# First expert layer of a two-layer transformer: norm, router and sort chunk by chunk, the work split anew over VectorE, ScalarE and GpSimd

## The chip, the cores and the metric

One Trainium2 chip, all 8 cores, one launch. Each core computes the first attention layer and the first expert layer for all 2048 tokens, and its own 256 tokens of the second attention and second expert layer. The metric is the device time in microseconds of the slowest core, the median of several runs. Cores 0 to 3 are one die, cores 4 to 7 the other.

## The reference

```python
x = layernorm(x + attention0(x))         # 2048 tokens of 128, windowed, 16 heads of 8
x = layernorm(x + experts0(x))
x = layernorm(x + attention1(x))         # causal, 16 heads of 64
x = layernorm(x + experts1(x))

def experts0(x):                         # 8 experts, hidden 512, top 2
    probs = softmax(x @ w_router)
    topk_w, topk_idx = top_k(probs, 2)   # weights are not renormalised
    h = gelu(x @ w1[i] + b1[i])          # for each chosen expert i
    out = h @ w2[i] + b2[i]
    return sum over the two chosen of topk_w * out
```

## The kernel before

A tile is 128 tokens, so there are T = 16 tiles; a chunk is TB = 4 tiles, NC = 4 chunks, which fill a PSUM bank of 512 columns when turned. Each `nc.Block()` gives every engine a program of its own, and the engines meet at its end. Inside a block only semaphores order them.

**End of `layer0_attention`.** The last head group's outputs come in four chunks. VectorE (step "output") divides, adds the residual (L734) and takes the statistics of a chunk with `norm_stats` (L131, L134). When all 16 tiles have statistics, ScalarE takes one square root (`norm_scalar`, L166), VectorE one reciprocal (L146) and normalises 13 tiles (L139), GpSimd the other 3; TensorE turns each tile (`norm_tensor`, L183) and ScalarE copies the four turned chunks to `xT` (L171). Then the block ends.

**`layer0_experts`, front.** SP stores x to `x_rows` in DRAM, then loads the pad rows and the next layer's weights. TensorE makes the router's logits of all tiles (L765). `Router.pick` on VectorE takes the peak of each token, the difference, waits for ScalarE's exponential, and from sum, reciprocal and product gets the probabilities; then the eight largest (L798) and their indices (L801) for each tile. Two products with the numbers of the experts give the one-hot `hot` (L1111). TensorE counts with two products (L989, L990). VectorE sorts the 32 x 128 pairs of token and choice into tiles of one expert each, with a chain of small operations (L1125 to L1144), and makes `ids` and the `marks` (L1151) in four pieces, with which 32 products (L993) find which token stands in which slot. From that come `source` (which row to gather, L1160), `owner` (which expert) and `target` (where to scatter). Meanwhile ScalarE rounds w2 (`w2_high`, high parts) and GpSimd subtracts (L961, low parts).

**Tile loop.** 39 tiles. GpSimd gathers 128 rows by an indirect DMA (L968), six tiles ahead; TensorE turns them (L1000), ScalarE and VectorE split them into high and low parts (`x_high`, `x_low`); the first-layer products (L1009 to L1012) need the expert mask `which` (L1169, from `mark(n)` on VectorE); ScalarE applies GELU (L1087), TensorE turns (L1019), ScalarE and VectorE split again (`high`, `low`), the second-layer products begin with L1026 and wait at the first tile for all eight parts of w2; VectorE adds the halves (`result`, L1196) and GpSimd scatters (L978) to `z_rows`.

**Tail.** SP reads `z_rows` back by chunks (L953). For each chunk VectorE adds both choices with their weights (L1213, L1217) and takes statistics; after the fourth chunk come square root, reciprocal, norm, turning and copies as at the end of the attention, and then the second layer.

Of the kernel before, what the change touches and what calls it, by code (L numbers as in the profile page):

```python
# [34 lines left out]
NORM_POOL = 3  # L35
# [78 lines left out]
class NormSems:  # L114


    def __init__(self, chip, tag):
# [4 lines left out]
        self.x, self.x_pool = chip.sem(f"{tag}_ln_x"), chip.sem(f"{tag}_ln_x_pool")  # L122
        self.xT_ps = chip.sem(f"{tag}_xT_ps")
        self.xT = chip.sem(f"{tag}_xT")
# [17 lines left out]
def norm_vector(chip, dve, ln):  # L142

    nc = chip.nc
    dve.wait_ge(ln.std, 1)
    nc.vector.reciprocal(chip.ln_rstd[:, :], chip.ln_std[:, :]).then_inc(ln.rstd, 1)  # L146
    dve.wait_ge(ln.rstd, 1)
    for t in range(T - NORM_POOL):
        norm_rows(chip, nc.vector, t).then_inc(ln.x, 1)
    dve.wait_ge(ln.x, T - NORM_POOL)  # L150


def norm_gpsimd(chip, pool, ln):

    nc = chip.nc
    pool.wait_ge(ln.rstd, 1)
    for t in range(T - NORM_POOL, T):
        norm_rows(chip, nc.gpsimd, t).then_inc(ln.x_pool, 1)
    pool.wait_ge(ln.x_pool, NORM_POOL)


def norm_scalar(chip, act, ln, transposed=True):

    nc = chip.nc
    act.wait_ge(ln.mv, T)
    nc.scalar.activation(chip.ln_std[:, :], chip.ln_mv[:, :, 1], ACT.Sqrt,  # L166
                         bias=chip.eps[:, 0:1]).then_inc(ln.std, 1)
    if transposed:
        for b in range(T // TB):
            act.wait_ge(ln.xT_ps, b + 1)  # L170
            nc.scalar.activation(chip.xT[:, b * BANK:(b + 1) * BANK], chip.ps[:, b, :],  # L171
                                 ACT.Copy).then_inc(ln.xT, 1)


def norm_tensor(chip, pe, ln):

    nc = chip.nc
    for t in range(T):
        if t < T - NORM_POOL:
            pe.wait_ge(ln.x, t + 1)  # L180
        else:
            pe.wait_ge(ln.x_pool, t + 1 - (T - NORM_POOL))
        last = nc.tensor.transpose(chip.ps[:, t // TB, t % TB * P:(t % TB + 1) * P],  # L183
                                   chip.x[:, t, :], chip.ident)
        if t % TB == TB - 1:
            last.then_inc(ln.xT_ps, 1)


def window(t):

    return max(t - 1, 0), min(t + 1, T - 1)

N0, K0, F0 = 8, 2, 512
FC0 = F0 // P
LOWER = P // 2
TILES0 = K0 * T + N0 - 1
TILE_COLS0 = TILES0 + 1
# [1684 lines left out]
```

## Time and profile before

| | us |
|---|---|
| median of 3 runs | 759.08 (758.55 to 776.34) |
| profiled execution, its own time | 757.43 |
| its span (slowest core, core 2) | 755.4 |
| spans of the cores | 729.1 to 755.4; median of cores 0 to 3 752.8, of 4 to 7 730.3 |
| busy: TensorE, VectorE, ScalarE, GpSimd | 614.0, 426.5, 328.8, 295.0 |

The profiled execution is one run, recorded by the hardware on every core; the span is from the first to the last instruction of a core, and the difference to its own time lies outside the instructions. Busy shares are averages over stages that have different limits. The stages on core 2: first attention to about 308, norm, router and sort to about 344, the tile loop to about 478, its tail to 504, the second layer from 508.

### The profile page before, as it was taken

To read this page: it belongs to the slowest core of one execution; us is meant where nothing else is said; L and a number is where in the kernel's file an instruction comes from. 1 tells how busy PE (TensorE), PEld (TensorE's weight loads), DVE (VectorE), ACT (ScalarE), POOL (GpSimd) and SP (SyncE) were. 2 spreads that over 40 slices of the span, in tenths; PEclk is the share of its full clock that TensorE was granted. 3 is DMA by queue.
4 is the path that set the end of the run, shared out by engine and by line. 5 is a ranking of instruction groups with operands and counts; after the bars stand their busy time and mean duration, and the time that the engine had idled before them with its cause. 6 is when DMAs were issued, how large, how long until landed. Compare 5 with 4: busy or idle time off the path is not lost. (4 is left out here: it accounts for less than half of the span.)

```text
span 755.4 us, 10981 instructions; the slowest of 8 cores (729.1 to 755.4 us)
## 1 busy us (share of the span) xinstructions
PE 614.0 (81%) x3453; PEld 422.9 (56%) x3464; DVE 426.5 (56%) x1271; ACT 328.8 (44%) x707; POOL 295.0 (39%) x338
## 2 busy tenths in 40 slices
PE   5696999989999986418888789326989999999796
PEld 2465655646666643307777677325545555556585
DVE  5069767966899934593443434467476655322323
ACT  2634568567655586504343333116122222232652
POOL 5000223322333367605655554220234465664251
PEclk9858899999999998557999999756699999999899
DMA  3202000200200600501111112409100000000000
GB/s 96 56 1 56 1 1 1 58 1 2 56 2 2 216 33 1 146 22 40 42 38 36 36 43 32 126 2 309 52 1 0 1 0 1 0 1 1 0 1 7
DMA packets 19961, 28.69 MB, mean 38 GB/s; under 512 B 2402, under 2 KB 14180, under 8 KB 19140
## 3 DMA queue, kind: packets, MB, share of 16 engines
q1 hardware_dynamic: 17412, 22.89, 10.9%
q0 software_dynamic: 2496, 5.12, 3.0%
q8 instruction: 30, 0.49, 0.3%
q14 instruction: 23, 0.19, 0.1%
HBM read 20.07 MB, written 3.74 MB: 32 GB/s over the span
## 5 line engine op out<-in xcount | busy, mean ns | idle before, releaser
L690 DVE CUSTOM_DVE_ANT_0 ps<-ps,const 128x384 f32<-128x384 f32 (+1 forms) x256 | 133.7, 564 | 33.6 <-PE ps L536 32.8
L645 ACT ACTIVATE a_probs<-ps 128x384 f32<-128x384 f32 (+1 forms) x256 | 110.2, 484 | 66.9 <-PE ps L554 66.1
L1453 POOL TENSOR_TENSOR a_total<-a_total,a_probs 128x512 f32<-128x512 f32 (+1 forms) x64 | 77.4, 1210 | 62.8 <-ACT a_probs L1583 62.4
L536 PE MATMUL ps<-a_k_own,a_q_st 128*128 128x384 f32 (+1 forms) x256 | 90.3, 380 | 9.0 <-DMA a_k_own<-a_k_st 4.7
L554 PE MATMUL ps<-a_q_st,a_k_own 128*128 128x384 f32 (+1 forms) x256 | 93.1, 385 | 5.1 <-DVE a_row_max L690 5.0
L1583 ACT ACTIVATE a_probs<-ps 128x512 f32<-128x512 f32 x72 | 41.3, 573 | 124.1 <-PE ps L1517 74.7
L474 POOL TENSOR_SCALAR_AFFINE_SELECT a_probs<-a_probs 128x512 f32<-128x512 f32 x60 | 40.1, 669 | 127.6 <-ACT a_probs L645 127.6
L1530 PE MATMUL ps<-a_probs,x 128*128 128x512 f32 (+1 forms) x144 | 71.1, 578 | 0.1
L1615 DVE TENSOR_REDUCE a_row_max<-ps 128x1 f32<-128x512 f32 (+3 forms) x80 | 47.6, 607 | 38.9 <-PE ps L1493 25.1
L554 PEld LDWEIGHTS ps<-a_q_st,a_k_own 128*128 128x128 f32 x256 | 47.5, 190 | 38.5 <-ACT a_probs L645 25.8
L1190 DVE TENSOR_TENSOR f_hT_lo<-ps,f_hT_hi 128x512 fp32r<-128x512 f32 x39 | 26.9, 691 | 72.8 <-ACT f_hT_hi L1093 52.9
L478 POOL TENSOR_SCALAR_AFFINE_SELECT a_probs<-a_probs 128x512 f32<-128x512 f32 x60 | 38.6, 644 | 72.1 <-ACT a_probs L645 72.1
L536 PEld LDWEIGHTS ps<-a_k_own,a_q_st 128*128 128x128 f32 x256 | 51.3, 205 | 21.6 <-ACT a_vT L615 7.1
L570 PE MATMUL ps<-a_probs,a_v_pv 128*32 128x256 f32 (+2 forms) x704 | 54.1, 404 | 5.7 <-POOL a_probs L478 3.3
L978 POOL DMA_INDIRECT z_rows<-f_out,f_target x39 | 38.4, 985 | 51.8 <-DVE f_out L1196 44.1
L1493 PE MATMUL ps<-a_x_hi,a_qk_hi 128*128 128x512 f32 (+3 forms) x80 | 46.1, 587 | 7.7 <-DVE a_row_max L1615 6.3
L968 POOL DMA_INDIRECT f_x_in<-x_rows,f_source x39 | 37.9, 971 | 30.1 <-DVE f_owner L1163 18.5
L1087 ACT ACTIVATE f_hid<-ps 128x512 f32<-128x512 f32 x39 | 23.4, 599 | 59.6 <-PE ps L1012 32.4
L890 PE MATMUL ps<-a_qk_hi,a_x_hi 128*128 128x512 f32 x72 | 47.3, 656 | 0.8 <-DVE a_shift L1628 0.8
L1635 DVE RECIPROCAL a_rec<-ps 128x512 f32<-128x512 f32 x8 | 26.9, 3358 | 35.9 <-PE ps L1538 35.9
L1030 PE MATMUL ps<-f_w,f_hT_hi 128*128 x156 | 28.8, 306 | 10.2 <-ACT f_hT_hi L1093 9.0
L690 DVE DVE_READ_ACCUMULATOR2_ANT a_row_max<- 128x1 f32 x256 | 35.9, 140 | 0.0
(271 smaller groups left out, 1284.9 us busy)
## 6 DMA issues: line engine op xcount, KB each, us to landing
f_w<-in_ffn SPq DMA_DIRECT2D x2, 3328.0 KB, 19.1
a_k_own<-a_k_st SPq DMA_DIRECT2D x16, 256.0 KB, 4.4
f_raw<-in_w SPq DMA_DIRECT2D x2, 2048.0 KB, 12.8
f_rows<-z_rows SPq DMA_DIRECT2D x8, 256.0 KB, 5.6
x<-in_x SPq DMA_DIRECT2D x4, 256.0 KB, 6.4
x_rows<-x SPq DMA_DIRECT2D x4, 256.0 KB, 3.7
f_x_in<-x_rows,f_source POOLq DMA_INDIRECT x39
z_rows<-f_out,f_target POOLq DMA_INDIRECT x39
```

Source lines behind the costliest of these rows:

```text
L474: nc.gpsimd.affine_select(out=pr[:, :, 0:P], in_=pr[:, :, 0:P], compare_op=ALU.is_gt, fill=0.0, base=0, pattern=[[0, G0], [1, P]], channel ...
L536: nc.tensor.matmul(bank[:, 0:(hi_t - lo + 1) * P], q_st[:, g % QB0, t * P:(t + 1) * P], k_own[:, b, a, lo * P:(hi_t + 1) * P], start=True, ...
L554: nc.tensor.matmul(ps[:, score_bank(u), (lo - kb + 1) * P:(hi_t - kb + 2) * P], k_own[:, b, a, kb * P:(kb + 1) * P], q_st[:, g % QB0, lo * ...
L570: last = nc.tensor.matmul(ps[quadrant(a), OUT_BANK + o % 2, u % TB * P:(v % TB + 1) * P], v_pv[:, b, kb, a, :], probs[:, (g * T + kb) % PB ...
L645: nc.scalar.activation(probs[:, (g * T + kb) % PB0, a, cols], ps[:, score_bank(u), cols], ACT.Exp, scale=SCALE0).then_inc(s_exp, 1)
L690: nc.vector.tensor_tensor_reduce(out=sc, in0=sc, in1=chip.const[:, CONST_MASK + (lo - t + 1) * P:CONST_MASK + (hi_t - t + 2) * P], scale=1 ...
L890: nc.tensor.matmul(out, w_hi, x_hi, start=start, stop=False, **kw)
L1453: nc.gpsimd.tensor_tensor(sums, sums, probs[:, u % NPB, lo:], ALU.add).then_inc(s_total, 1)
L1493: last = nc.tensor.matmul(ps[:, n % ROW_BANKS, 0:width], queries, x_hi[:, keys], start=True, stop=not diag)
L1530: nc.tensor.matmul(ps[:, MIX_BANK + m % 2, lo:], chip.x[:, kt, :], probs[:, n % NPB, lo:], start=kt == 0, stop=n == last_unit(m), skip_gro ...
L1583: nc.scalar.activation(probs[:, u % NPB, lo:], ps[:, SCORE_BANK + u % SCORE_BANKS, lo:], ACT.Exp, scale=SCALE1).then_inc(s_exp, 1)
L1615: nc.vector.reduce_max(row_max[:, t * HALVES1 + half, piece:piece + 1], ps[:, n % ROW_BANKS, 0:width], AX.X).then_inc(s_max, 1)
```

## The change

- **End of attention.** Tiles 0 to 7 get their square root on ScalarE ahead of its last copy, and reciprocal and bias (minus mean times reciprocal) on VectorE between outputs 2 and 3; ScalarE normalises them with one activation each (scale and bias from per-row operands). Turning and copying leave this block, and so do the norms of tiles 8 to 15.
- **Start of the experts.** TensorE turns and routes by chunks, while VectorE normalises tiles 8 to 13 and GpSimd 14 and 15. SP stores the first half of x at once and the second after its norm.
- **Picks.** Maxima and indices are taken from the logits, half by half. The differences to the peak go to ScalarE for exponentials of all logits and of the chosen two, and the gates are formed inside the tile loop, at n = 3.
- **Marks.** VectorE makes two of four pieces; ScalarE makes two, as Relu(1 - Abs(slot number - slot)).
- **w2.** The eight subtractions for the low parts go from GpSimd to VectorE, between the first steps of the tile loop.
- **GELU table.** A GELU of one column is placed ahead of the loop.
- **Tail.** Each chunk gets its own square root, reciprocal and bias; ScalarE normalises its four tiles; TensorE turns and ScalarE copies it while VectorE goes on.

```diff
 # layer0_attention, ScalarE
+                        if (g, n) == (NG0 - 1, TB - 1):
+                            act.wait_ge(ln.mv, HALF0)
+                            nc.scalar.activation(chip.ln_std[:, 0:HALF0], chip.ln_mv[:, 0:HALF0, 1], ACT.Sqrt, bias=chip.eps[:, 0:1]).then_inc(ln.std, 1)
-                norm_scalar(chip, act, ln)
+                act.wait_ge(ln.rstd, 2)
+                for t in range(HALF0):
+                    nc.scalar.activation(chip.x[:, t, :], chip.y[:, t, :], ACT.Identity, scale=chip.ln_rstd[:, t:t + 1], bias=ln.bias[:, t:t + 1]).then_inc(ln.x, 1)
+                act.wait_ge(ln.x, HALF0)
 # VectorE
-                norm_vector(chip, dve, ln)
+                            if n == TB // 2:
+                                dve.wait_ge(ln.std, 1)
+                                nc.vector.reciprocal(chip.ln_rstd[:, 0:HALF0], chip.ln_std[:, 0:HALF0]).then_inc(ln.rstd, 1)
+                                dve.wait_ge(ln.rstd, 1)
+                                nc.vector.scalar_tensor_tensor(out=ln.bias[:, :], in0=chip.ln_mv[:, 0:HALF0, 0], scalar=-1.0, in1=chip.ln_rstd[:, 0:HALF0],
+                                                               op0=ALU.mult, op1=ALU.mult).then_inc(ln.rstd, 1)
 # layer0_experts, SP
+                sp.dma_start(stored[:, 0:EARLY, :], chip.x[:, 0:EARLY, :]).then_inc(s_stored, 16)
+                sp.wait_ge(s_x, T - EARLY - POOLED)
+                sp.wait_ge(s_x_pool, POOLED)
+                sp.dma_start(stored[:, EARLY:T, :], chip.x[:, EARLY:T, :]).then_inc(s_stored, 16)
 # GpSimd
-                for e in range(N0):
-                    pool.wait_ge(s_w2_hi, e + 1)
-                    nc.gpsimd.tensor_tensor(w2[:, e, :, 1, :], experts.raw2[:, e, :, :], w2[:, e, :, 0, :].bitcast(F32), ALU.subtract).then_inc(s_w2_lo, 1)
+                pool.wait_ge(s_rstd, 1)
+                for t in range(T - POOLED, T):
+                    norm_rows(chip, nc.gpsimd, t).then_inc(s_x_pool, 1)
 # TensorE
+                turned(0, None)
+                turned(1, None)
+                pe.wait_ge(experts.s_small, 48)
+                routed(0)
+                turned(2, normed)
+                routed(1)
+                turned(3, normed)
+                routed(2)
+                routed(3)
...
-                norm_tensor(chip, pe, ln)
+                for c in range(NC):
+                    turned(c, lambda t: pe.wait_ge(s_x, T - EARLY - POOLED + t + 1))
 # ScalarE
+                nc.scalar.activation(chip.ln_std[:, EARLY:T], chip.ln_mv[:, EARLY:T, 1], ACT.Sqrt, bias=chip.eps[:, 0:1]).then_inc(s_std, 1)
+                copied(0)
+                copied(1)
...
+                act.wait_ge(s_less, 2)
+                nc.scalar.activation(less[:, :, :], less[:, :, :], ACT.Exp).then_inc(s_exp, 1)
+                nc.scalar.activation(chosen[:, :, :], chosen[:, :, :], ACT.Exp).then_inc(s_exp, 1)
+                act.wait_ge(s_part, 1)
+                for piece in range(HALF_PIECES, PIECES0):
+                    for j in range(piece * PER, (piece + 1) * PER):
+                        last = nc.scalar.activation(marks[:, j, :], slot_numbers[:, :], ACT.Abs, bias=away_slot[:, j:j + 1])
+                    last.then_inc(s_mark_act, 1)
+                    act.wait_ge(s_mark_act, 2 * (piece - HALF_PIECES) + 1)
+                    of = slice(piece * PER, (piece + 1) * PER)
+                    nc.scalar.activation(marks[:, of, :], marks[:, of, :], ACT.Relu, bias=1.0, scale=-1.0).then_inc(s_mark_act, 1)
...
+                nc.scalar.activation(n_bias[:, 0:1], chip.eps[:, 0:1], ACT.Gelu_apprx_tanh).then_inc(s_const, 1)
...
-                norm_scalar(chip, act, ln)
+                for c in range(NC):
+                    tiles_of = slice(c * TB, (c + 1) * TB)
+                    act.wait_ge(s_mv, (c + 1) * TB)
+                    nc.scalar.activation(chip.ln_std[:, tiles_of], chip.ln_mv[:, tiles_of, 1], ACT.Sqrt, bias=chip.eps[:, 0:1]).then_inc(s_std, 1)
+                    act.wait_ge(s_rstd, c + 2)
+                    for t in range(c * TB, (c + 1) * TB):
+                        nc.scalar.activation(chip.x[:, t, :], chip.y[:, t, :], ACT.Identity, scale=chip.ln_rstd[:, t:t + 1], bias=n_bias[:, t:t + 1]).then_inc(s_x, 1)
+                    if c:
+                        copied(NC + c - 1)
+                copied(NC + NC - 1)
 # VectorE
-                then, _ = router.pick(dve)
+                dve.wait_ge(s_std, 1)
+                nc.vector.reciprocal(chip.ln_rstd[:, EARLY:T], chip.ln_std[:, EARLY:T]).then_inc(s_rstd, 1)
+                dve.wait_ge(s_rstd, 1)
+                for t in range(EARLY, T - POOLED):
+                    norm_rows(chip, nc.vector, t).then_inc(s_x, 1)
+                pick(0, 2)
+                pick(2, 4)
...
+                low_w2(0)
+                x_low(0)
+                low_w2(1)
+                x_low(1)
...
+                low_w2(2)
+                low_w2(3)
                 for n in range(TILES0 + 2):
...
+                    if n < 2:
+                        low_w2(4 + 2 * n)
+                        low_w2(5 + 2 * n)
+                    if n == GATES_AT:
+                        dve.wait_ge(s_exp, 2)
+                        done(nc.vector.reduce_sum(total[:, :], less[:, :, :], AX.X))
+                        done(nc.vector.reciprocal(rec[:, :], total[:, :]))
+                        done(nc.vector.tensor_tensor(gates[:, :, :], chosen[:, :, :], rec[:, :].unsqueeze(2).to_broadcast([P, T, K0]), ALU.mult))
```

`turned(c)` is four transposes of chunk c, `routed(c)` its four router products, `copied(c)` ScalarE's copy of the turned chunk, `pick(c0, c1)` copies the logits of these chunks from PSUM and takes maxima and indices of their tiles. EARLY is 8, POOLED 2, HALF0 8.

## Rows read from the trace of the kernel before

**Rows 1.** Timeline of VectorE, end of attention: start us, us, line, operation [idle before].

```profile
286.71 1.66 DVE L734 TENSOR_TENSOR y<-y,x 128x512 f32<-128x512 f32 x1
...
299.50 0.36 DVE L134 BATCH_NORM_AGGREGATE ln_mv<-ln_stats 128x2 f32<-128x6 f32 x4
...
300.70 0.69 DVE L734 TENSOR_TENSOR y<-y,x 128x512 f32<-128x512 f32 x1
...
303.24 3.60 DVE L139 TENSOR_SCALAR x<-y,ln_mv,ln_rstd 128x128 f32<-128x128 f32 x13
```

**Rows 2.** Timeline of ScalarE, end of attention and start of the experts' block.

```profile
298.07 0.60 ACT L655 ACTIVATE a_oT<-ps 128x512 f32<-128x512 f32 x1 [3.85 <-PE ps L570]
298.68 1.28 ACT L166 ACT_TABLE_LOAD   x1
302.61 0.31 ACT L166 ACTIVATE ln_std<-ln_mv,eps 128x16 f32<-128x16 f32 x1 [2.65 <-DVE ln_mv L134]
...
308.05 0.60 ACT L171 ACTIVATE xT<-ps 128x512 f32<-128x512 f32 x1 [0.30 <-PE ps L183]
308.94 0.31 ACT L1066 ACTIVATE f_upper<-const 128x128 bf16<-128x128 f32 x1 [0.29 <-PEq L435]
309.15 0.29 ACT L1067 ACTIVATE f_ones<-const 128x128 bf16<-128x128 f32 x1
```

**Rows 3.** Timeline of TensorE, from the last attention outputs to the sort.

```profile
295.87 1.12 PE L592 MATMUL ps<-const,a_oT 128*128 128x128 f32 x4
...
298.81 0.63 PE L592 MATMUL ps<-const,a_oT 128*128 128x128 f32 x4 [0.81 <-ACT a_oT L655]
...
308.96 4.64 PE L765 MATMUL ps<-f_w_router,xT 128*128 128x8 f32 x32 [0.94 <-PEq L435]
322.85 0.37 PE L989 MATMUL ps<-f_hot,f_ones 128*128 128x256 bf16 x1 [9.25 <-DVE f_hot L1111]
...
336.40 0.45 PE L993 MATMUL ps<-f_ids,f_marks 128*128 128x40 f16 x8 [0.69 <-DVE f_marks L1151]
```

**Rows 4.** Timeline of VectorE, slot numbers and marks of the sort.

```profile
328.22 0.17 DVE L1143 TENSOR_SCALAR f_part_i<-f_slot_i 128x32 int32<-128x32 int32 x1
...
331.71 4.63 DVE L1151 TENSOR_TENSOR f_marks<-f_part,f_slot_numbers 128x1024 f16<-128x1024 f16 x4
```

**Rows 5.** The scatters, core 2 then core 5: ns min/median/max, first and last start us.

```profile
L978 POOL DMA_INDIRECT z_rows<-f_out,f_target x39: 963/987/1007, 352.5 to 477.2; - x39
...
L978 POOL DMA_INDIRECT z_rows<-f_out,f_target x39: 965/985/1007, 352.9 to 453.7; - x39
```

**Rows 6.** Timeline of VectorE in the tail of the experts' layer.

```profile
487.05 0.36 DVE L134 BATCH_NORM_AGGREGATE ln_mv<-ln_stats 128x2 f32<-128x6 f32 x4
488.24 1.14 DVE L1213 SCALAR_TENSOR_TENSOR y<-f_rows,f_top,x 128x128 f32<-128x128 f32 x4 [0.82 <-DMA f_rows<-z_rows]
...
497.77 0.36 DVE L134 BATCH_NORM_AGGREGATE ln_mv<-ln_stats 128x2 f32<-128x6 f32 x4
```

**Rows 7.** Timeline of ScalarE in the same tail.

```profile
502.70 1.12 ACT L171 ACTIVATE xT<-ps 128x512 f32<-128x512 f32 x2 [0.42 <-PE ps L183]
```

**Rows 8.** Timeline of VectorE, picks and one-hot.

```profile
317.63 1.19 DVE L798 MAX8 f_top<-f_rprobs 128x8 f32<-128x8 f32 x16
...
320.97 0.16 DVE L801 FIND_INDEX8 f_index<-f_top,f_rprobs 128x8 uint32<-128x8 f32 x1
...
321.43 1.27 DVE L1111 TENSOR_TENSOR f_hot<-const,f_index_f 128x128 bf16<-128x128 f32 x2
```

**Rows 9.** Timeline of GpSimd, end of attention.

```profile
286.51 1.31 POOL L269 TENSOR_TENSOR f_w_lo<-f_raw,f_w_hi 128x512 fp32r<-128x512 f32 x1
...
303.31 2.52 POOL L139 TENSOR_SCALAR x<-y,ln_mv,ln_rstd 128x128 f32<-128x128 f32 x3 [5.96 <-DVE ln_rstd L146]
```

**Rows 10.** Timeline of VectorE, third tile of the loop.

```profile
346.83 0.41 DVE L1169 TENSOR_SCALAR f_which<-const,f_mine 128x128 fp32r<-128x128 f32 x1
```

**Rows 11.** Timeline of TensorE, first second-layer product.

```profile
350.20 0.31 PE L1026 MATMUL ps<-f_b_tab,f_which 128*128 128x128 f32 x1
```

More of the change, by code:

```diff
@@ L990, in _, with turned @@
-                nc.tensor.matmul(ps[:, COUNT_BANK + 1, 0:N0 * PAIRS], upper[:, :], flat_hot, start=True, stop=True).then_inc(s_counted, 1)
-                for j in range(PAIRS):
-                    pe.wait_ge(s_mark, j // (PAIRS // PIECES) + 1)
-                    last = nc.tensor.matmul(ps[:, ID_BANK, 0:TILE_COLS0], marks[:, j, :], ids[:, j, :], start=j == 0, stop=j == PAIRS - 1)
-                last.then_inc(s_counted, 1)
+                def turned(c, done):
+                    for t in range(c * TB, (c + 1) * TB):
+                        if done is not None:
+                            done(t)
+                        last = nc.tensor.transpose(ps[:, c, t % TB * P:(t % TB + 1) * P], chip.x[:, t, :], chip.ident)
+                    last.then_inc(s_xT_ps, 1)
@@ new lines, in routed, with normed @@
+                def routed(c):
+                    pe.wait_ge(s_xT, c + 1)
+                    for t in range(c * TB, (c + 1) * TB):
+                        last = nc.tensor.matmul(ps[:, LOGIT_BANK + c, t % TB * N0:(t % TB + 1) * N0], chip.xT[:, t * P:(t + 1) * P], router_w[:, :],
+                                                start=True, stop=True)
+                    last.then_inc(s_logits, 1)
+                def normed(t):
+                    if t < T - POOLED:
+                        pe.wait_ge(s_x, t - EARLY + 1)
+                    else:
+                        pe.wait_ge(s_x_pool, t - (T - POOLED) + 1)
@@ new lines, in _ @@
+                nc.tensor.matmul(ps[:, COUNT_BANK + 1, 0:N0 * PAIRS0], upper[:, :], flat, start=True, stop=True).then_inc(s_counted, 1)
+                for piece in range(PIECES0):
+                    if piece < HALF_PIECES:
+                        pe.wait_ge(s_mark, piece + 1)
+                    else:
+                        pe.wait_ge(s_mark_act, 2 * (piece - HALF_PIECES) + 2)
+                    for j in range(piece * PER, (piece + 1) * PER):
+                        last = nc.tensor.matmul(ps[:, ID_BANK, 0:COLS0], marks[:, j, :], ids[:, j, :], start=j == 0, stop=j == PAIRS0 - 1)
@@ new lines, in _ @@
+                dve.wait_ge(s_std, 1)
[5 more added lines that the diff above has]
+                pick(2, 4)
+                numbers = chip.const[:, CONST_COUNT:CONST_COUNT + N0].unsqueeze(1).to_broadcast([P, T, N0])
+                for k in range(K0):
+                    last = nc.vector.tensor_tensor(hot[:, :, k, :].rearrange("p e t -> p t e"), numbers, index_f[:, :, k:k + 1].to_broadcast([P, T, N0]),
+                                                   ALU.is_equal)
@@ new lines, in _ @@
+                done(last)
+                assert steps[0] == HOT
+                wide = lambda n: top[:, :, 0:1].to_broadcast([P, T, n])
+                nc.vector.tensor_tensor(less[:, :, :], logits[:, :, :], wide(N0), ALU.subtract).then_inc(s_less, 1)
+                nc.vector.tensor_tensor(chosen[:, :, :], top[:, :, 0:K0], wide(K0), ALU.subtract).then_inc(s_less, 1)
+                wide = [P, N0, PAIRS0]
+                totals, before_me = (ps[:, COUNT_BANK + i, 0:N0 * PAIRS0] for i in range(2))
@@ L1153, in _ @@
-                flags = [P, TILE_COLS0, N0]
+                for piece in range(HALF_PIECES):
+                    shape, of = [P, PER, P], slice(piece * PER, (piece + 1) * PER)
+                    nc.vector.tensor_tensor(marks[:, of, :], part[:, 0, of].unsqueeze(2).to_broadcast(shape), slot_numbers[:, :].unsqueeze(1).to_broadcast(shape),
+                                            ALU.is_equal).then_inc(s_mark, 1)
+                flags = [P, COLS0, N0]
                 done(nc.vector.tensor_tensor(past[:, :, :], end[:, :].unsqueeze(1).to_broadcast(flags),
```

276 lines of the change are left out of this document (134 added, 142 removed).

## The prediction, made before the change was run

> **What bounds the kernel now.** I read the table of results first: the profiled execution took 757.43 us, the median is 759.08, the span 755.4, so 2.0 us lie outside the span; I make the sum against 757.43 and add the 1.65 us back for the median. A change of under about 2% (15 us) can't be told from none here. Then the timelines of each engine around the stretch that the change touches, since the busy shares are averages over unlike stages.
>
> Between the last attention group and the first expert tile the work is one chain. VectorE ends the last statistics at 302.57, just before ScalarE's square root [rows 1, 2]. It normalises tile by tile from 303.24 [rows 1], TensorE turns the tiles, ScalarE copies them until 308.65, and the next block starts 0.27 us later, at 308.92 [rows 2]. The router runs on TensorE to 313.60 [rows 3]. VectorE picks and sorts alone, and TensorE has its one count product at 322.85 after 9.25 us idle [rows 3]. The marks follow [rows 4], and the last identity product ends at 336.85 [rows 3], with the source list right behind it. Nothing else is due: every microsecond taken from this chain moves all that follows.
>
> The tile loop (39 tiles) is another matter. Its scatters run from 352.5 to 477.2 on core 2, which sets the time, and from 352.9 to 453.7 on core 5, with the same code [rows 5]. So on the slow die something else than the engines' own work paces it. The tail is VectorE's again: four chunks, then the norm, and ScalarE's last copy at 503.82 [rows 6, 7].
>
> **The end of attention.** VectorE gets a reciprocal and a small bias product between outputs 2 and 3, after 299.86 [rows 1]. I price them at 0.5 us with their waits (its small operations last about 0.2 us, as the shift at 328.22 [rows 4]), so its end goes to 303.1. The early square root and its table load lie in the 3.85 us in which ScalarE waits before its last copy at 298.07 [rows 2], and cost nothing; without that cover 1.6 us. ScalarE then normalises 8 tiles from 300.35. No row shows an activation with two per-row operands. Below: 128 columns without one start every 0.21 us [rows 2]. Above: the square root with one such operand takes 0.31 us for 16 columns, as long as a plain 128-column copy; by the 0.60 us of 512 columns a column is 0.76 ns, so 112 columns are 0.09 us and an operand costs about 0.1 [rows 2]. I take 0.41 for two and 0.31 for one, since that row is the nearest. 8 x 0.41 = 3.3, end 303.65, next block at 303.9. The old one began at 308.92.
>
> The Trainium skill (ScalarE: Activation LUTs, What ACT_TABLE_LOAD costs) prices each per-row operand at 93 ns. The estimate above from the rows agrees.
>
> **Norm, turning and router.** In the new block VectorE, with GpSimd beside it, normalises tiles 8 to 15 in the time in which TensorE already turns 0 to 7 and routes chunk 0. VectorE's thirteen took 3.60 us and GpSimd's three 2.52 [rows 1, 9], so six and two are done by about 306.1, before they are due. So this norm, 3.6 us of chain before, is hidden, and TensorE is the chain: 16 transposes at 0.16 (four in 0.63) to 0.28 (four in 1.12), I take 0.21, between them, 3.4 us; 16 router products in 4.64 as before [rows 3]. 303.9 + 8.0 = 311.9, where the logits were complete at 313.6. The ends are 311.2 and 313.1. ScalarE's copies of chunks (0.6 us each) fit between.
>
> **Picks.** Taken from logits, they lose the peak, difference, exponential, sum, reciprocal and product that stood ahead of the maxima (313.63 to 317.63 [rows 3, 8]). Half of the picks are made before the last logits come: chunks 0 and 1 are routed by 308.8 and picked by 311.1. After 311.9 remain copy 0.2, eight maxima 0.6 (sixteen took 1.19), eight indices 1.1 (after 318.8, the last of sixteen starting at 320.97), cast 0.2, and the two one-hot products 1.27 [rows 8]: 315.4. The one-hot was complete at 322.70. **Gain 7.3 us.** The differences for the gates go out in the 0.56 us in which VectorE waits for the count product: nothing added. If that cover is gone, 0.4. The store of tiles 8 to 15 now waits on SP for the norm, with the pad rows and the next layer's weights queued behind it; they start about 5 us sooner than before all the same, and the gathers want the store some 20 us later. Nothing is lost.
>
> A contention goes too: a VectorE sum of 512 columns took 1.66 us where 0.69 is usual [rows 1], when GpSimd ran a subtraction from 286.51 [rows 9]. GpSimd's eight w2 subtractions beside the old picks are now gone. The picks I priced are not among those slowed, so I add no gain. The Trainium skill (SBUF — State Buffer, Who interferes with whom) calls this an exclusive lock between the two engines; by it the product of probabilities before the maxima was slow too, and it is removed in any case.
>
> **Marks.** VectorE makes two pieces, 2.3 us in place of 4.63 from 331.71 [rows 4]. ScalarE makes the other two, from the slot numbers just after 328.4 [rows 4]: eight one-operand activations of 128 columns at 0.31 are 2.5, one Relu over 1024 columns 0.60 + 0.39 = 1.0, twice, with 0.1 of waits 7.1 us. Kept on the old clock, its last piece is ready at 328.6 + 7.1 = 335.7, TensorE's eight products take 0.45: 336.2, where it was 336.85 [rows 3]. VectorE's own pieces are done by 334.1, and ScalarE is idle before. **Gain 0.6.** With the plain 0.21 per activation it would be 1.4, VectorE then being last.
>
> **Start of the loop.** The w2 subtractions, 8 x 0.6 to 0.69 us by the 512-column sum at 300.70 [rows 1], are now VectorE's. Two lie in its waits for the first two gathers. Two follow the target list, ending at about 346.1 on the old clock, before the third tile's low part, which was just ahead of the mask at 346.83 [rows 10]. Two follow at n = 0 and push that mask to 348.1; TensorE wants it four products and four transposes ahead of 350.20 [rows 11], at about 348.4, so nothing. The last two come at n = 1, to 351.35, and TensorE's first second-layer product, at 350.20, waits for all eight: **cost 1.2**. On GpSimd the first scatter and the seventh gather wait for the target list, which comes later but before the sixth gather has been issued. The gates at n = 3 are three small operations, 0.7 us, ahead of mask 5; VectorE has about that idle in a tile, 0 to 0.5, I take 0. The GELU table, loaded ahead, was hidden before as well: 0.
>
> **Tail.** Each chunk now ends with square root, reciprocal and bias, about 0.75 us during which VectorE waits. For chunk 0 that is covered: it ends at 487.4, and chunk 1 started at 488.24 on its rows' arrival [rows 6, 7]. Chunks 1 and 2 push it by 1.5, so the last statistics end at 499.6 in place of 498.1. Then 0.8, four ScalarE norms at 0.41 (1.65), the last transpose 0.3, two copies, ScalarE's end about 503.1, before 502.70 + 1.12 = 503.8 [rows 6, 7]. **Gain 0.7**, from +0.3 lost to 1.5.
>
> **Sum.** 7.3 + 0.6 - 1.2 + 0.7 = 7.4 us. 757.43 - 7.4 = 750.0 for the profiled execution, 751.7 against the median. With the bounds of the terms 749 to 755.
>
> **The rivals.** (a) *The loop hides the slip, or runs a little shorter.* On the slow die the loop is longer by 24 us than on the other [rows 5], so TensorE's late first tile may vanish in its stalls: 8.6 us of gain, 750.5; should the stalls fall differently by 0.1 us a tile, 746.6. Range 743 to 750. For: the difference of the dies. Against: nothing in the loop's own code is changed.
> (b) *ScalarE's half of the marks is the new bound.* If Abs and Relu need a table each, four loads of 1.28 us [rows 2] lie in the piece chain, and the last mark comes 5 us later: 757. For: ScalarE loads a table for each of exponential, GELU and square root here. Against: copies after a square root need none [rows 2]. The Trainium skill (ScalarE: Activation LUTs, Rules for kernel authors) says to give relu to VectorE, up to about three times as fast. The Trainium skill (ScalarE: Activation LUTs, Table sets: the hidden batching unit) puts abs and relu in every set, which speaks against a reload. By the first rule the split is no gain; by the rows it is 0.6, and the sum would be 6.8 without it.
> (c) *Slower: the loop's pace on the slow die.* All of the gain lies in front of a loop of 39 tiles whose pace isn't set by its engines there. If the changed phase of gathers and scatters, or VectorE's extra work at its start, makes a tile 0.19 us longer the 7.4 us are gone; at 0.4 us, two thirds of what the dies differ by per tile, it ends at 767. Range 758 to 770. For: 24 us between dies with equal code. Against: the loop begins with the same six gathers.
> (d) *The front doesn't shorten*, since the block's start waits for something else than what I followed (instruction load, the drain of attention): 758.
>
> **Chances.** Forecast 0.58, (a) 0.18, (b) 0.07, (c) 0.11, (d) 0.06. The range leaves out (c) for the most part and the far end of (a): 744 to 758. Faster by over 2% (under 743.9) 0.04, slower by over 2% (over 774.3) 0.02, within 0.94.
>
> **What would show it.** The experts' block starts at about 304 after the attention; logits complete 8 us later; the one-hot is complete near 315.4, the last identity product ends near 329; ScalarE's marks end later than VectorE's; TensorE's first second-layer product waits for VectorE's w2 subtractions; chunks of the tail start 4.0 us apart in place of 3.3; no table load between Abs and Relu. I am wrong if the loop from first to last scatter differs from 124.7 us by over 5 on the slowest core, or if ScalarE's per-row activations start over 0.5 us apart.

## The result, and the profile after

| | before | after |
|---|---|---|
| median of the timed runs, interleaved on one chip (4 each) | 758.82 us | 747.08 us (746.20 to 748.59) |
| ratio after / before, 95% interval | | 0.9847 (0.9818 to 0.9877) |
| profiled execution | 757.43 us | 747.48 us |
| span of the slowest core | 755.4 us (core 2) | 745.7 us (core 3) |
| span, median of cores 0 to 3 / 4 to 7 | 752.8 / 730.3 us | 744.7 / 720.3 us |

The kernel is 1.5% faster: inside the range, with a gain of 11.7 us where 7.4 was forecast. In some executions the cores of one die run slower whatever the kernel (776.34 us in one of the four before); ratios leave such runs out, medians of times do not. The first reading is the span of each core of the changed kernel. All eight are shorter than before, where they were 746.3, 752.3, 755.4, 753.2, 732.1, 729.1, 731.2 and 729.4 us, so the gain is not one of a single die.

```profile
core: us from the first to the last instruction, mean granted TensorE clock
core 0: 744.6 us, clock 0.901
core 1: 744.8 us, clock 0.906
core 2: 741.7 us, clock 0.912
core 3: 745.7 us, clock 0.903
core 4: 722.5 us, clock 0.910
core 5: 719.9 us, clock 0.919
core 6: 720.6 us, clock 0.912
core 7: 719.2 us, clock 0.909
```

Next I cut the timelines of all eight cores at the same events in both kernels. The table is the median over the cores, in us.

| stretch | before | after | change | forecast |
|---|---|---|---|---|
| statistics of output 2 to the last statistics | 2.72 | 3.06 | +0.34 | +0.5 |
| to the logits complete | 12.28 | 11.25 | -1.0 | -2.2 (from core 2's 11.03) |
| to the one-hot | 8.44 | 3.64 | -4.8 | -5.6 (from core 2's 9.1) |
| to the last identity product | 14.15 | 13.48 | -0.67 | -0.6 |
| source list to the first loop product | 6.03 | 6.41 | +0.38 | 0 |
| to the first second-layer product | 6.45 | 7.30 | +0.85 | +1.2 |
| to the first scatter | 2.35 | 2.20 | -0.15 | 0 |
| last scatter to the tail's first addition | 7.52 | 7.58 | +0.07 | 0 |
| first addition to the last statistics | 13.15 | 14.95 | +1.8 | +1.5 |
| to ScalarE's last copy | 6.06 | 3.59 | -2.5 | -2.2 |
| last copy to the next block's first product | 4.08 | 0.30 | **-3.8** | 0 |

These changes of medians add up to -9.5. Taken as one sum for each core, from the last statistics of attention to the next layer's first product without the stretch from first to last scatter, it is 80.1 to 82.5 before (median 81.1) and 70.8 to 72.0 after (71.4): 9.7 us, or 9.3 with the 0.34 ahead of it. The profiled executions differ by 9.95. The timed difference was 11.7, 9.4 and 8.1 in three groups of runs (the last two are the controls below), so the sum accounts for the gain to within what these measurements can tell. Loop and unchanged stages are not in the sum, and on a single core they move by some us: the spans shrink by 1.7 (core 0) to 13.7 (core 2).

**The front.** TensorE of core 2 after the change, from the end of attention (columns as in [rows 3]):

```profile
302.18 1.94 PE L964 MATMUL ps<-const,x 128*128 128x128 f32 x8 [5.07 <-PEq L392]
304.05 1.84 PE L971 MATMUL ps<-f_w_router,xT 128*128 128x8 f32 x8
305.75 1.09 PE L964 MATMUL ps<-const,x 128*128 128x128 f32 x4
306.63 1.71 PE L971 MATMUL ps<-f_w_router,xT 128*128 128x8 f32 x8
...
309.09 3.42 PE L971 MATMUL ps<-f_w_router,xT 128*128 128x8 f32 x16
...
316.30 0.37 PE L993 MATMUL ps<-f_hot,f_ones 128*128 128x256 bf16 x1 [3.79 <-DVE f_hot L1180]
...
329.18 0.45 PE L1001 MATMUL ps<-f_ids,f_marks 128*128 128x40 f16 x8 [0.73 <-ACT f_marks L1102]
```

The 9.25 us of idle before the count product [rows 3] is 3.79. But the router's 16 products, recorded as 32 instructions, last 1.84 + 1.71 + 3.42 = 6.97 us where they lasted 4.64. The windows of core 2 (columns: stretch, length, busy us and instructions of PE, PEld, DVE, ACT and POOL, granted clock, DMA share, GB/s) show the clock; first before:

```profile
300.00:305.00 5.00, 1.36 (x5) 0.88 (x5) 4.45 (x20) 0.31 (x1) 1.69 (x3) 0.63 0.00 0
305.00:310.00 5.00, 4.05 (x23) 3.02 (x21) 1.84 (x8) 3.45 (x8) 1.20 (x4) 0.69 0.03 8
310.00:315.00 5.00, 3.60 (x24) 3.50 (x24) 0.71 (x4) 4.98 (x11) 4.95 (x5) 0.65 0.94 237
```

and the same core after:

```profile
300.00:305.00 5.00, 2.82 (x13) 2.55 (x13) 3.28 (x16) 3.40 (x9) 2.07 (x4) 0.57 0.36 106
305.00:310.00 5.00, 5.00 (x26) 5.00 (x26) 1.74 (x21) 1.27 (x3) 0.00 (x0) 0.50 0.70 188
```

TensorE is busy without a pause from 305 to 310, and all of it at 0.50, the level of 1.2 GHz. Before, the stretch had both levels on this core.

VectorE of core 2 after, from the norm to the last two w2 subtractions:

```profile
302.74 1.84 DVE L136 TENSOR_SCALAR x<-y,ln_mv,ln_rstd 128x128 f32<-128x128 f32 x6
...
312.77 0.64 DVE L1164 MAX8 f_top<-f_logits 128x8 f32<-128x8 f32 x8
...
314.88 1.27 DVE L1180 TENSOR_TENSOR f_hot<-const,f_index_f 128x128 bf16<-128x128 f32 x2
...
325.32 2.36 DVE L1218 TENSOR_TENSOR f_marks<-f_part,f_slot_numbers 128x1024 f16<-128x1024 f16 x2
...
343.05 1.28 DVE L1248 TENSOR_TENSOR f_w<-f_raw,f_w 128x512 fp32r<-128x512 f32 x2
```

and ScalarE of the same core:

```profile
298.52 3.19 ACT L616 ACTIVATE x<-y,a_ln_bias,ln_rstd 128x128 f32<-128x128 f32 x8 [2.19 <-DVE a_ln_bias L702]
...
322.17 2.44 ACT L1098 ACTIVATE f_marks<-f_slot_numbers,f_away_slot 128x128 f16<-128x128 f16 x8 [5.08 <-DVE f_away_slot L1210]
324.64 1.06 ACT L1102 ACTIVATE f_marks<-f_marks 128x1024 f16<-128x1024 f16 x1
...
328.07 1.06 ACT L1102 ACTIVATE f_marks<-f_marks 128x1024 f16<-128x1024 f16 x1
...
494.04 1.65 ACT L1138 ACTIVATE x<-y,f_n_bias,ln_rstd 128x128 f32<-128x128 f32 x4 [0.44 <-DVE f_n_bias L1309]
495.60 1.26 ACT L1076 ACTIVATE xT<-ps 128x512 f32<-128x512 f32 x2
```

VectorE's norms of tiles 8 to 13 are done at 304.58, long before the logits; after the last logits the eight maxima take 0.64 us and the one-hot is complete at 316.15. ScalarE's eight norms take 3.19 us (0.40 each; 0.41 forecast), the eight Abs 2.44 (0.30; 0.31 forecast), a Relu 1.06 (1.0 forecast). No table load stands between them. VectorE's marks end at 327.68 and ScalarE's at 329.13: ScalarE is last, and TensorE's final products wait for it.

**The end of the tail.** ScalarE's last copy ends at 495.60 + 1.26 = 496.86 after the change and at 503.82 before [rows 7]. GpSimd of core 2 before, at the same place (a "POOLq" releaser is GpSimd's own sequencer: nothing the profile shows held it):

```profile
498.86 2.51 POOL L139 TENSOR_SCALAR x<-y,ln_mv,ln_rstd 128x128 f32<-128x128 f32 x3 [20.68 <-DVE ln_rstd L146]
508.23 0.20 POOL L1440 MEMSET a_row_max<- 128x128 f32 x1 [6.85 <-POOLq L941]
```

and after:

```profile
471.62 0.97 POOL L954 DMA_INDIRECT z_rows<-f_out,f_target  x1 [0.31 <-issue]
497.12 0.20 POOL L1531 MEMSET a_row_max<- 128x128 f32 x1 [24.53 <-POOLq L914]
```

Before, the next layer starts 4.4 us after ScalarE's last copy, but 6.85 us after GpSimd's last norm, and it is exactly 6.85 on all eight cores. After, the last scatter is GpSimd's last instruction and the next layer starts 0.26 us behind ScalarE's copy. The prediction has no term for this gap.

### The profile page after: what moved, and what is told of

It is laid out like the page before. It is cut to its first block and busy times, and to the rows that moved or that the text cites. A ratio compares the mean times of both kernels' runs of the same rounds, so it can differ in the third digit from the quotient of the medians.

```text
span 745.7 us, 11028 instructions; the slowest of 8 cores (719.2 to 745.7 us)
## 1 busy us (share of the span) xinstructions
PE 613.7 (82%) x3464; PEld 420.7 (56%) x3464; DVE 425.6 (57%) x1270; ACT 346.7 (46%) x755; POOL 283.4 (38%) x326
## 5 line engine op out<-in xcount | busy, mean ns | idle before, releaser
L492 PEld LDWEIGHTS ps<-a_k_own,a_q_st 128*128 128x128 f32 x256 | 49.2, 197 | 23.3 <-ACT a_vT L570 7.5
L942 POOL DMA_INDIRECT f_x_in<-x_rows,f_source x39 | 39.5, 1013 | 37.0 <-DVE f_owner L1230 26.8
```

Of the source, the lines that this page charges most:

```text
L492: nc.tensor.matmul(bank[:, 0:(hi_t - lo + 1) * P], q_st[:, g % QB0, t * P:(t + 1) * P], k_own[:, b, a, lo * P:(hi_t + 1) * P], start=True, ...
```

## The experiments

The kernels were run in three groups of four, each with the kernel before beside it: experiments 1 to 4 on chip 0 (756.81 us, 19 runs), 5 to 8 on chip 1 (759.12, 11 runs), 9 to 12 on chip 0 (756.84, 18 runs). "Stretch sum" is the sum for each core told above (70.8 to 72.0 in the changed kernel). Where no cores are named, a stretch is the median over the eight. The letters A to E in the quoted expectations are theories on three matters: the gap at the end of the tail (1 to 3), the router's time (4 and 10), and the subtractions of w2 beside VectorE (7 and 9). Lines of code are shortened at "...".

**1. The kernel before, with GpSimd's norms of the tail given to VectorE.**

```diff
-                norm_gpsimd(chip, pool, ln)
...
-                norm_tensor(chip, pe, ln)
+                norm_tensor(chip, pe, ln, 0)
...
-                norm_vector(chip, dve, ln)
+                norm_vector(chip, dve, ln, 0)
```

> The kernel before, but in the tail of the experts' layer VectorE normalises all 16 tiles and GpSimd none. Theory A (GpSimd leaves a block in which it has issued indirect DMAs only 6.85 us after its last instruction, so its late norm held the end of the block): the gap from ScalarE's last copy of xT to the next block's first product falls from 4.1 us to 0.3, VectorE's three more tiles cost 0.8, together 3.1 to 3.4 us faster, 755.6. Theory B (the gap belongs to the step into the second layer's block, instruction fetch or branch): the gap stays at 4 us and the time is 0.8 us longer, 759.7.

Measured: 752.47 us, ratio 0.9941 (0.9926 to 0.9957). The gap from last copy to next block is 0.30 us. GpSimd of core 2:

```profile
467.42 0.97 POOL L978 DMA_INDIRECT z_rows<-f_out,f_target  x1 [0.31 <-issue]
493.63 0.20 POOL L1439 MEMSET a_row_max<- 128x128 f32 x1 [25.24 <-POOLq L941]
```

Theory A holds. Giving the old kernel's VectorE three norms more, with nothing else of the change, gains 4.3 us (756.81 to 752.47). The 0.8 us that the three norms were expected to cost did not show: last statistics to last copy is 6.02 for 6.06.

**2. The changed kernel, with one small memset by GpSimd after the tail's last norm.** The reverse of 1.

```diff
+                pool.wait_ge(s_x, T - EARLY - POOLED + T)
+                nc.gpsimd.memset(zeros[:, 0:1], 0.0).then_inc(s_x_pool, 1)
```

> The changed kernel with one GpSimd memset of one column that waits for the last normalised tile of the tail. Theory A: the next block begins 6.85 us after that memset, which is about 5.5 us later than in the changed kernel (gap from the last xT copy to the first product 5.8 us in place of 0.3), 752.6. Theory B: no change, 747.1.

Measured: 752.77 us, ratio 0.9948 (0.9920 to 0.9977). The gap is 5.73 us. GpSimd of core 2:

```profile
489.36 0.10 POOL L957 MEMSET f_zeros<- 128x1 f32 x1 [23.38 <-ACT x L1140]
496.16 0.21 POOL L1533 MEMSET a_row_max<- 128x128 f32 x1 [6.70 <-POOLq L914]
```

A memset of 0.10 us costs 5.4 us (5.73 for 0.30), since the block can't end until 6.70 us after it. What instruction comes last doesn't matter, only when.

**3. The kernel before, with the tail's norm in a block of its own**, in which GpSimd has norms but no indirect DMA.

```diff
-                norm_gpsimd(chip, pool, ln)
...
+        with nc.Block() as block:
+            @block.gpsimd
+            def _(pool):
+                norm_gpsimd(chip, pool, ln)
...
```

> The kernel before with its tail (adding, statistics, norm, turning, copies) in a block of its own; the reads of the rows are still issued in the first block. Theory A in its narrower form (the 6.85 us go with the indirect DMAs of the same block, not with a GpSimd norm): the first block ends 6.85 us after GpSimd's last scatter, about 1 us after the first rows have landed; the tail's block, with GpSimd's late norm in it, ends 0.3 us after the last copy; together about 3 us faster, 756. A wider form (any GpSimd compute makes a block's end late once indirect DMAs were used): the gap stays at 4.1 us and the split costs 1 us more, 760.

Measured: 754.99 us, ratio 0.9967 (0.9952 to 0.9982). GpSimd of core 2, second block:

```profile
494.35 2.52 POOL L139 TENSOR_SCALAR x<-y,ln_mv,ln_rstd 128x128 f32<-128x128 f32 x3 [21.80 <-DVE ln_rstd L146]
499.95 0.20 POOL L1453 MEMSET a_row_max<- 128x128 f32 x1 [3.08 <-POOLq L1207]
```

The same three norms are followed by the next layer 3.08 us later, and these 3.08 are ScalarE's, whose last copy ends at 499.68, 0.27 us ahead of it. So GpSimd needs 3.08 us or less to leave a block without indirect DMAs, and 6.70 to 6.85 to leave one with them. The first of the two blocks says nothing on this: SP's issues of the tail's rows held it to 480.0. That the scatters themselves have to drain isn't the reason: in the kernel before the last one starts at 477.2 [rows 5], over 20 us before the norms. The second block lacks more than the DMAs: GpSimd's subtractions and its loop of waits are gone from it too. But the attention's block has such work on GpSimd and no indirect DMA, and there the next block's first GpSimd instruction, at 308.92, comes 3.09 us behind the end of the three norms [rows 9]. The kernel as a whole gains 1.8 us and not the 3 expected: last scatter to first addition, with the extra end of a block in it, is 10.1 for 7.5.

**4. The changed kernel, with 16 transposes of the identity behind attention's last product**, to keep TensorE busy until the block starts. This asks why the router takes 6.97 us.

```diff
+                for j in range(WARM):
+                    nc.tensor.transpose(ps[:, 5, j % TB * P:(j % TB + 1) * P], chip.ident, chip.ident)
```

> The changed kernel with 16 more transposes of the identity into an unused PSUM bank at the end of the attention block, where TensorE otherwise idles 2.8 us. Theory C (the front's 8.9 us of transposes and router products, 8.0 in the prediction, come from a granted clock that has fallen to 0.5 in that idle time): with TensorE busy until the block's end the clock stays at 1.0 in it, and transposes and router products take 6 to 7 us; up to 2.5 us faster, 744.6 to 746. Rival D (these products are bound by weight loads and by the waits between chunks, or the clock falls all the same): no change, 747.1.

Measured: 746.84 us, ratio 0.9871 (0.9846 to 0.9896). The 16 took 1.91 us, and TensorE was idle again for 3.32 us before the block. On core 2:

```profile
296.23 1.91 PE L552 MATMUL ps<-const 128*128 128x128 f32 x16
301.46 1.07 PE L967 MATMUL ps<-const,x 128*128 128x128 f32 x8 [3.32 <-PEq L393]
```

The first eight transposes then take 1.07 in place of 1.94, but the router products still 6.49 to 6.99, and last statistics to logits is 10.63 for 11.25. So neither theory C nor D had it right alone, and that is too little to tell them apart; it was repeated as 10.

**5. The changed kernel again**, a control on chip 1.

> The changed kernel itself, unaltered, as a control on the same chip as the next three. Every theory: about 9.5 to 11.5 us faster than the kernel before, and on the slow die the loop from first to last scatter takes 123 to 127 us.

Measured: 749.68 us, ratio 0.9841 (0.9783 to 0.9900), stretch sum 70.7 to 72.3, as in the first profile. The scatters' stretch was 101.0 to 102.8 us on cores 0 to 3 and 122.7 to 125.4 on cores 4 to 7, the reverse of [rows 5]. The longer loop thus goes with a place on the chip that is not the same on every chip, and not with the code or data of cores 0 to 3.

**6. The changed kernel, with all marks on VectorE.**

```diff
-        HALF_PIECES = PIECES0 // 2
+        HALF_PIECES = PIECES0
...
-                        last = nc.scalar.activation(marks[:, j, :], slot_numbers[:, :], ACT.Abs, ...)
...
```

> The changed kernel with all four pieces of marks on VectorE, none on ScalarE. By the sum of the prediction: the split is worth 0.6 us, so the stretch from one-hot to the last identity product goes from 13.48 us back to about 14.1 and the time is 0.6 us longer. Rival (the rule that VectorE is the faster place, and ScalarE's pieces are a bound of their own): the stretch stays at 13.5 or shrinks.

Measured: 748.23 us, ratio 0.9850 (0.9798 to 0.9901), not to be told from the control. One-hot to last identity product is 14.31 for 13.48, so the split is worth 0.83 us (0.6 forecast). VectorE of core 2 is back at the line of before:

```profile
327.92 4.63 DVE L1209 TENSOR_TENSOR f_marks<-f_part,f_slot_numbers 128x1024 f16<-128x1024 f16 x4
```

**7. The changed kernel, with the w2 subtractions back on GpSimd.**

```diff
+                for e in range(N0):
+                    pool.wait_ge(s_w2_hi, e + 1)
+                    nc.gpsimd.tensor_tensor(w2[:, e, :, 1, :], ... ALU.subtract)...
...
-                low_w2(0)
...
```

> The changed kernel with the eight w2 subtractions back on GpSimd, right after its two norms. Theory E (the two engines block each other on shared operands, so moving the subtractions off GpSimd freed the picks): from the first product of the loop to the first second-layer product 0.9 us less (6.45 for 7.4), but the stretches from logits to one-hot (3.64) and from one-hot to the last identity product (13.48) grow by 1 to 3 us together; net 0 to 2 us slower. Rival (no blocking on these small operations): only the 0.9 us gain, 746.2.

Measured: 748.26 to 755.96 us in six runs, which give no ratio, so I go by the stretches: logits to one-hot 6.07 for 3.64, one-hot to last identity product 14.85 for 13.48, first loop product to first second-layer product 6.25 for 7.30. In all +2.4 + 1.4 - 1.05, near 2.7 us longer, about 2.4 in the stretch sums (72.0 to 75.0). VectorE of core 2, beside eight subtractions of GpSimd from 311.00 to 320.99:

```profile
313.88 0.88 DVE L1172 CAST f_index_f<-f_index 128x16 f32<-128x16 uint32 x1
314.80 3.00 DVE L1183 TENSOR_TENSOR f_hot<-const,f_index_f 128x128 bf16<-128x128 f32 x2
```

The one-hot is 3.00 us here and 1.27 in the changed kernel, and the cast 0.88 for 0.17. The eight maxima ahead of them take 0.64 us in both, so not every operation is slowed. Theory E holds, and costs somewhat more than the 0 to 2 us expected.

**8. The changed kernel, with the reciprocals of the tail one chunk later and the w2 subtractions earlier**, two ahead of the wait for the last identity product, the rest pair by pair until n = 0.

```diff
+                    if c:
+                        finish(c - 1)
...
-                    if n < 2:
-                        low_w2(4 + 2 * n)
-                        low_w2(5 + 2 * n)
+                    if n == 0:
+                        low_w2(6)
+                        low_w2(7)
```

> The changed kernel with two moves on VectorE. First, in the tail the reciprocal and bias of a chunk come after the additions of the next, so that VectorE doesn't wait for ScalarE's square root: the stretch from the first addition to the last statistics goes from 14.95 to about 13.8. Second, two w2 subtractions are made in the 1.65 us in which VectorE waits for the last identity product, and none at n = 1: the stretch from the loop's first product to the first second-layer product goes from 7.4 to 6.45. Together 2 us faster than the changed kernel if the loop passes it on; a rival in which the loop on the slow die swallows the second: 1.1 us.

Measured: 748.50 us, ratio 0.9852 (0.9794 to 0.9910), not to be told from the control. Both stretches did what was asked: first loop product to first second-layer product 6.20 for 7.30, first addition to last statistics 13.61 for 14.95. But last statistics to last copy went from 3.59 to 4.54: chunk 2's norms now come later on ScalarE, and its last square root stands behind them. Of the tail's 1.3 us 0.4 is left; the stretch sum is 69.1 to 70.9.

**9. The kernel before, with the picks from logits alone**, all else as it was; GpSimd keeps its subtractions.

```diff
-                then, _ = router.pick(dve)
...
+                for t in range(T):
+                    last = nc.vector.max(router.top[:, t, :], logits[:, t, :])
...
```

> The kernel before with one part of the change alone: maxima and indices from the logits of all tiles, the exponentials and gates later, everything else as before, GpSimd's w2 subtractions too. By the sum of the prediction the stretch from logits to one-hot falls from 8.44 us by 3.7 (4.0 of peak, difference, exponential, sum, reciprocal and product, less 0.3 for the copy), to 4.7. Theory E (GpSimd's subtractions block VectorE's operations with two SBUF operands, as in the run with w2 on GpSimd, where the one-hot took 3.0 us and not 1.27): the one-hot, now earlier, falls beside the subtractions, and stretch and sort keep 1.5 to 3 us of it, so that the gain to the last identity product is 1 to 2.5 us.

Measured: 755.33 us, ratio 0.9979 (0.9965 to 0.9994). Logits to one-hot is 6.35 (5.48 to 7.53) for 8.44. VectorE of core 2, beside GpSimd's subtractions from 310.88 to 320.70:

```profile
318.58 1.00 DVE L1129 CAST f_index_f<-f_index 128x128 f32<-128x128 uint32 x1
319.61 2.23 DVE L1132 TENSOR_TENSOR f_hot<-const,f_index_f 128x128 bf16<-128x128 f32 x2
```

The shorter way runs into the subtractions that the longer one had let pass: 1.00 for a cast of 0.23 and 2.23 for a one-hot that took 1.27 at 321.43 [rows 8], after they had ended. The cores fall into two groups by how long their router took. Where the logits are early (as on core 2), 8.9 to 9.1 us became 7.2 to 7.5, so under 2 of the 3.7 us came. Where they are late, 8.0 became 5.5: on core 0 cast and one-hot are 0.23 and 1.27 again, clear of the subtractions, and the 2.5 us are all that stood between peak and maxima there. Theory E holds here too.

**10. As 4, with 36 transposes.**

> The changed kernel with 36 warming transposes in place of 16 at the end of the attention block, so that TensorE is busy until close to its end. Theory C (the clock falls in the idle time): transposes and router products take 9 us or less where they took 11.25 cold and 10.6 with 16 (from VectorE's last statistics to the last logits). Rival D (the clock falls during the router's own products, whatever stood before): 10.3 to 10.8 again.

Measured: 744.97 us, ratio 0.9834 (0.9815 to 0.9853), 3.8 us under the control of its group. Last statistics to logits is 8.26 for 11.25 at the median, but it has two groups: on five cores the router products take 4.99 to 5.31 us, on three (2, 5 and 7) 6.45 to 6.63, with the stretch at 10.3 to 10.4. So a busy TensorE ahead of the block gets the loss back on five cores (theory C), and on three it gets little more than the transposes' part (as D has it). Core 2 is one of the three: its granted clock was 1.00 from 295 to 303 us, and 0.51 from 303 to 306, where the router's products are. On core 3, with the same 1.14 us of idle before the block, the products start at 306.90; the clock was 1.00 from 295 to 309 and 0.62 from 309 to 312. So it falls inside the router on both, in the first eight recorded products on core 2 and in the last sixteen on core 3.

```profile
301.29 1.07 PE L967 MATMUL ps<-const,x 128*128 128x128 f32 x8 [1.14 <-PEq L393]
...
307.39 3.42 PE L974 MATMUL ps<-f_w_router,xT 128*128 128x8 f32 x16
```

**11. The changed kernel with the edits of 8 and 10.**

> The changed kernel with all the repairs: 36 warming transposes, two w2 subtractions ahead of the wait for the last identity product and none at n = 1, and the reciprocal of a tail chunk after the next chunk's additions. From the segments measured one by one: 0.6 to 2.2 us for the clock, 1.1 for w2, 0.4 for the tail, together 2.1 to 3.7 us faster than the changed kernel, faster than both.

Measured: 744.15 us, ratio 0.9828 (0.9810 to 0.9846), stretch sum 65.8 to 69.4. It is the fastest of all, 4.6 us below the control of the same group (experiment 12), with intervals apart; 2.1 to 3.7 were expected, and by the medians of the stretch sum (67.8 for 71.4) it is 3.6. It is not to be told from 10. The router's gain came on four cores here (5.08 to 5.41 us), on the others the products take 6.43 to 6.60.

**12. The changed kernel again**, a control in the last group.

> The changed kernel unaltered, on the same chip as the three others: from the last statistics of the attention to the next layer's first product, the loop left out, 71 to 72 us as before, against 80 to 82.5 of the kernel before.

Measured: 748.79 us, ratio 0.9903 (0.9866 to 0.9939), stretch sum 70.3 to 72.8. The ratio is higher than the first 0.9847, the stretches are the same.

## Why the prediction was right, and where it was wrong

**End of attention.** Right: +0.34 for +0.5. The early root and table load cost nothing.

**Norm, turning and router.** The mechanism held: the norm of tiles 8 to 15 is hidden and TensorE is the chain. The size of the step "16 router products in 4.64 as before" failed: it is 11.25 us from last statistics to logits, where 8.8 was forecast. I took the row of core 2, and in the kernel before these products take 4.64 to 4.83 on cores 2, 3, 5 and 7, but 6.97 on the other four. The same view of core 0 before has them so:

```profile
308.56 6.97 PE L765 MATMUL ps<-f_w_router,xT 128*128 128x8 f32 x32 [0.95 <-PEq L435]
```

After the change all eight take 6.97 to 6.99, at a granted clock of 0.50. What TensorE did before: 5.07 us idle, then transposes. The idle stretch alone doesn't decide it: in the kernel before, cores 0, 1, 3 and 5 all idle 4.87 us ahead of the transposes, and the products then take 6.97 us on the first two and 4.83 and 4.81 on the others. Experiment 10 shows that work put into that stretch shortens the products on five cores; why the clock falls earlier on the other three is open.

**Picks.** Right in what remained: logits to one-hot 3.64 us for 3.5. The front as a whole gained 7.3 by the forecast and 1.0 + 4.8 - 0.34 = 5.5 by the median of the cores: the router took 2.4 more, and the median core had 0.6 more to lose than core 2. But the step "so I add no gain" for the contention missed what the move of w2 does here. Experiment 7 shows that with the subtractions left on GpSimd the new picks take 6.1 us in place of 3.6. The sum came out right partly by luck: cast and one-hot, which the subtractions slow, were priced from rows behind their end, and the maxima, priced beside them, aren't slowed. The product of probabilities was slow in the kernel before, at 1.29 us on core 2:

```profile
316.31 1.29 DVE L794 TENSOR_TENSOR f_rprobs<-f_rexp,f_rrec 128x128 f32<-128x128 f32 x1
```

In the changed kernel an operation of the same shape on two SBUF tiles, with no subtraction beside it, takes 0.29:

```profile
316.19 0.29 DVE L1185 TENSOR_TENSOR f_less<-f_logits,f_top 128x128 f32<-128x128 f32 x1
```

So about 1 us of the gain ahead of the maxima was contention, counted in the sum under the length of the chain. The Trainium skill (SBUF — State Buffer, Who interferes with whom) has the two engines lock each other out; the trace agrees, with 3.00 us for a one-hot of 1.27.

**Marks.** Right: -0.67 for -0.6, and 0.83 by experiment 6. ScalarE was last, as forecast, and rival (b) has no table load to rest on. The Trainium skill (ScalarE: Activation LUTs, Rules for kernel authors) would have relu on VectorE. The measurement decides: with VectorE busy in the same stretch, half of the marks on the slower engine gains 0.83.

**Start of the loop.** Nearly right: the first second-layer product does wait for VectorE's subtractions, at +0.85 for +1.2. TensorE of core 2 after:

```profile
344.38 0.33 PE L1034 MATMUL ps<-f_b_tab,f_which 128*128 128x128 f32 x1 [1.09 <-DVE f_w L1248]
```

Missed: the first loop product comes 0.4 us later too, as GpSimd's issue of a gather beside these subtractions takes 1.33 to 1.39 us, where it takes 0.95 in the kernel before and again in experiment 7:

```profile
332.77 1.33 POOL L942 DMA_INDIRECT f_x_in<-x_rows,f_source  x1 [0.30 <-issue]
```

**Loop.** Right: 125.0 us from first to last scatter on core 2 where it was 124.7, so neither rival (a) nor (c) came. Over all cores it grew, by 0.4 to 4.8 (median 1.2). The changed loop has the gates in it, 0.7 us by the prediction, taken as 0; whether they cost anything is not resolved, as the same stretch on core 2 was 124.7 in the kernel before and 114.9 in experiment 1, with the same loop.

**Tail.** Both terms held: the statistics 1.8 later for 1.5 (chunks 3.9 us apart), the end 2.5 shorter for 2.2. What failed is the step that takes ScalarE's end, "before 502.70 + 1.12 = 503.8", for the end of the tail. It ended the work of the layer, but not the block: 4.1 us lay behind it (4.45 on core 2). I had read the timeline of each engine up to its last row in the block and never the gap to the next block's first row. The rows had the contrast to hand: at the other end the experts' block started 0.27 us behind ScalarE's last copy [rows 2], with GpSimd's same three norms in the block [rows 9] but no indirect DMA. This is 3.8 us, the largest miss, and the reason for a gain beyond the forecast. Rival (d) was this mechanism, looked for at the wrong block and with the wrong sign.

**In sum**: 3.8 us more at the block's end and 0.1 in the two small stretches before the first scatter and behind the last, less 1.8 at the front, turn 7.4 into the table's 9.5. Two misses of opposite sign partly cancel here; without the gap, for which the forecast had no term, its own terms measure 5.6. The rest to the timed 11.7 is not resolved: the controls gave 9.4 and 8.1, and the profiled executions differ by 9.95.

## What to carry to other kernels

Read the gap between the last instruction of a block and the first of the next on every core, and ask which engine left last: an engine with one late instruction can hold all of them after the work is done. In a kernel like this, give GpSimd nothing late in a block where it issued indirect DMAs. Before you price with a row, read the same row on the other cores, above all on TensorE, whose two clocks made 4.64 and 6.97 us of the same products. And when a chain on VectorE is shortened, look at what GpSimd does beside the new, earlier instructions, not the old ones.

## What the runs showed of the hardware that was not expected

- GpSimd's way out of a block lasts 6.70 to 6.85 us after its last instruction in the one block here that has indirect DMAs, 3.08 to 3.09 us or less in two that have none. After a last instruction early enough it is hidden wholly.
- TensorE at 1.2 GHz through 5 us in which it was busy for all 5.00; with 36 transposes ahead the router's products took 4.99 to 5.31 us on five of eight cores, and 6.45 to 6.63 on three.
- A cast of 16 columns took 0.88 us beside GpSimd's subtraction, where the changed kernel's takes 0.17 with none beside it; GpSimd's issue of a gather took 1.33 to 1.39 in place of 0.95 beside VectorE's. The exclusion works in both directions, and on small operations too.
- Which die has the loop of about 124 us and which that of about 101 changed from chip 0 to chip 1. The cause stays open.
